# A transformer block: order of transposes and weight loads in the attention head loop, and how many gathers are out at the end

**Profile.** The page is one execution under the profiler, slowest core; times in us unless marked ns, Lnnn a source line. Parts: engine busy times, 40 slices in busy tenths (PEclk is TensorE's granted clock), DMA queues, the critical chain, the costliest instruction groups (busy, mean ns, idle before and its releaser), DMA issues.

```text
span 2116.2 us, 33069 instructions
## 1 busy us (share of the span) xinstructions
PE 2006.9 (95%) x9863; PEld 1503.0 (71%) x9865; DVE 1394.5 (66%) x3219; ACT 1103.7 (52%) x1638; POOL 382.9 (18%) x393
## 2 busy tenths in 40 slices
PE   6899999999999999999999999899999999999978
PEld 3677766777667677767776676667887778777767
DVE  7687676786686767866867877656554853333367
ACT  4476666675675756656756757542334134444311
POOL 5211010110110110101101101434000222222364
PEclk9999999999999999999999999999999999999999
DMA  6488787788878877877888788896432079999665
GB/s 214 85 161 161 155 163 158 155 168 161 168 154 161 170 157 149 169 159 153 166 159 168 155 168 166 183 199 190 146 100 66 1 227 296 318 302 317 212 189 169
DMA packets 932173, 366.06 MB, mean 173 GB/s; under 512 B 754800, under 2 KB 885920, under 8 KB 932128
## 3 DMA queue, kind: packets, MB, share of 16 engines
q1 hardware_dynamic: 921888, 331.93, 69.6%
q0 software_dynamic: 10240, 33.56, 5.1%
HBM read 138.86 MB, written 41.94 MB: 85 GB/s over the span
## 4 chain that ended last, share of the span: by engine, by line
PE 60%; SPq 11%; DVE 10%; DMA 6%; issue 5%; ACT 5%; POOL 2%; another core or an unknown queue 1%; DVEq 0%; ACTq 0%; POOLq 0%
SPq L472 8%; PE gen L1572 8%; PE gen L1574 8%; PE gen L1573 8%; PE strip L1572 5%; PE strip L1574 5%; PE strip L1573 5%; PE strip L1868 5%; PE pv L1572 4%; PE pv L1574 4%; PE pv L1573 4%; DMA pT<-p_lo 2%; PE strip L1875 2%; ACT p_hi L861 2%; ACT exps L852 2%
## 5 line engine op out<-in xcount | busy, mean ns | idle before, releaser
L1179 DVE SCALAR_TENSOR_TENSOR p_lo<-exps,rinv,p_hi 128x512 f16<-128x512 f32 (+3 forms) x256 | 390.9, 1553 | 64.3 <-ACT p_hi L861 63.7
L852 ACT ACTIVATE exps<-exps,nbias 128x128 f32<-128x128 f32 (+15 forms) x256 | 306.9, 1200 | 164.0 <-DVE nbias L1165 164.0
L861 ACT ACTIVATE p_hi<-exps,rinv 128x512 f16<-128x512 f32 (+3 forms) x256 | 334.7, 1353 | 86.9 <-DMA pT<-p_lo 55.6
L1155 DVE TENSOR_SCALAR_CACHE_REDUCE exps<-strip 128x512 f32<-128x512 f32 x384 | 253.1, 687 | 150.6 <-PE strip L1574 148.2
L1572 PE MATMUL strip<-kT_hi,qT_hi 128*128 128x512 f32 (+3 forms) x640 | 241.2, 377 | 43.6 <-DVE kT_lo L1127 37.3
L1573 PE MATMUL strip<-kT_lo,qT_hi 128*128 128x512 f32 (+3 forms) x640 | 237.8, 372 | 0.0
L1574 PE MATMUL strip<-kT_hi,qT_lo 128*128 128x512 f32 (+3 forms) x640 | 237.6, 371 | 0.0
L1572 PE MATMUL pv<-pT,v 128*128 128x512 f16 (+3 forms) x640 | 223.1, 349 | 7.8 <-DMA pT<-p_lo 7.8
L709 POOL TENSOR_TENSOR wq_lo<-wq_raw,wq_hi 128x512 fp32r<-128x512 f32 x16 | 20.6, 1291 | 1117.8 <-ACT wq_hi L831 1117.8
L1573 PE MATMUL pv<-pT,v 128*128 128x512 f16 (+3 forms) x640 | 222.6, 348 | 0.0
L1574 PE MATMUL pv<-pT,v 128*128 128x512 f16 (+3 forms) x640 | 219.5, 348 | 0.0
(11 more groups left out here) (236 smaller groups left out, 4289.8 us busy)
## 6 DMA issues: line engine op xcount, KB each, us to landing
at_dram<-at_f SPq DMA_DIRECT2D x64, 256.0 KB, 2.6
wg_sb<-in_L_ffn_Wg SPq DMA_DIRECT2D x64, 256.0 KB
wu_sb<-in_L_ffn_Wu SPq DMA_DIRECT2D x64, 256.0 KB
wd_sb<-in_L_ffn_Wd SPq DMA_DIRECT2D x64, 256.0 KB
yb_dram<-yb SPq DMA_DIRECT2D x64, 256.0 KB
a_f<-at_dram SPq DMA_DIRECT2D x58, 256.0 KB, 2.9
pT<-p_hi SPq DMA_TRANSPOSE x320, 3.4
pT<-p_lo SPq DMA_TRANSPOSE x320, 3.3
```

The source lines that it names most:

```text
L852: nc.scalar.activation(row, row, ACT.Exp, bias=nbias[:, t:t + 1], accum_out=rsum[:, t:t + 1]).then_inc(row_probs, 1)
L861: nc.scalar.activation(p_hi16[:, 0:j + 1, t, :], row, ACT.Copy, scale=rinv[:, t:t + 1]).then_inc(p_hi, 1)
L1155: nc.vector.tensor_scalar(exps[:, t, 512 * ch:512 * ch + w], strip[u % STRIPS][:, 0:w], SCALE, None, ALU.mult, ALU.max, accum_out=cmax[:, ...
L1179: nc.vector.scalar_tensor_tensor(p_lo16[:, 0:j + 1, t, :], row, rinv[:, t:t + 1], p_hi16[:, 0:j + 1, t, :], ALU.mult, ALU.subtract).then_i ...
```

**Starting point.**

| | before |
|---|---|
| median of 3 runs | 2116.16 us (2114.26 to 2117.55) |
| profiled execution | 2118.04 us, span 2116.2 us |
| TensorE busy | 2006.9 us, 95% |
| VectorE busy | 1394.5 us, 66% |
| ScalarE busy | 1103.7 us, 52% |
| GpSimd busy | 382.9 us, 18% |
| DMA, hardware queue | 69.6% of 16 engines |
| chain that ended last | PE 60%, SyncE's queue 11%, DVE 10%, DMA 6%, issue 5%, ACT 5% |

**Computes.**

```python
q = jnp.einsum('bpm,hmd->bphd', h, Q_w) + Q_b            # k, v alike
logits = jnp.einsum('bqhd,bkhd->bhqk', q, k) / math.sqrt(d_head)
logits = jnp.where(causal_mask, NEG, logits)
scores = jax.nn.softmax(logits, axis=-1)
attn = jnp.einsum('bhqk,bkhd->bqhd', scores, v)
x = x + ga * (jnp.einsum('bqhd,hdm->bqm', attn, O_w) + O_b)
...
xb = zeros.at[eid, pos].set(flat[tok], mode='drop')      # tokens to experts
yb = jnp.einsum('ech,ehd->ecd', silu(xb @ Wg) * (xb @ Wu), Wd)
y = yb[eid, pos] * w                                     # back to tokens
out = zeros.at[tok].add(y) + shared_experts(flat)
x = x + gb * out
```

**Modification.** In the second block's stage (j = 1) the transpose of the block's values moves from the end of the stage before to behind the two transposes of the first rows' `p_hi`. The weight loads of the next head move from ahead of that stage to behind its last transposes; in the last head the loads of the output projection's weights move alike. Each gather gets a semaphore of its own, waits for the gather three before it, and is waited for one by one where VectorE adds it.

```diff
-        GATHS = 4
+        GATHS, GATHERS_OUT = 4, 3
...
-        g_landed = [sem(f"g_landed{i}") for i in range(GATHS)]
+        g_landed = [[sem(f"g_landed{i}_{k}") for k in range(TOPK)] for i in range(GATHS)]
...
                 for g in range(j + 1):
                     wait_alone(pv_group, slot_free(groups_before(j) + g, h))
                     turn_pair(h, j, 0, g, 0)
+                if j == 1:
+                    turn_values(h, 1, h)
                 wait_alone(p_lo, h * NT + (TB * j + 2))
                 for g in range(min(j + 1, QB - 1)):
                     turn_pair(h, j, 0, g, 1)
...
                 turn_first_rows(h, j)
                 turn_last_rows(h, j)
+                if j == 1:
+                    load_weights(h)
                 if prev is not None:
                     store_at(*prev)
-                if nxt is not None and nxt[1] > 0:
+                if nxt is not None and nxt[1] > 1:
                     turn_values(*nxt, nxt[0])
 
             stage(0, 0, None, (0, 1))
             with sp.Fori(0, H - 1) as h:
-                load_weights(h)
                 for hh, j, prev, nxt in stages(h, False):
                     stage(hh, j, prev, nxt)
...
-            for hd in range(0, 3):
+            turn_first_rows(H - 1, 1)
+            turn_last_rows(H - 1, 1)
+            for hd in range(6):
                 load_wo(hd)
-            turn_first_rows(H - 1, 1)
-            for hd in range(3, 6):
-                load_wo(hd)
-            turn_last_rows(H - 1, 1)
             store_at(H - 1, 0)
...
                 for k in range(TOPK):
-                    if k == TOPK // 2 and t >= 1:
-                        pool.wait_ge(g_landed[(t - 1) % GATHS], 16 * TOPK * ((t - 1) // GATHS + 1))
+                    n = t * TOPK + k - GATHERS_OUT
+                    if n >= 0:
+                        pool.wait_ge(g_landed[n // TOPK % GATHS][n % TOPK], 16 * (n // (TOPK * GATHS) + 1))
                     nc.gpsimd.indirect_dma_start(
                         out=gath[t % GATHS][:, k, :], out_offset=None, in_=yb_dram,
                         in_offset=bass.IndirectOffsetOnAxis(ap=slot_u[:, t, k:k + 1], axis=0)
-                    ).then_inc(g_landed[t % GATHS], 16)
+                    ).then_inc(g_landed[t % GATHS][k], 16)
...
                 for t in COMBINE[step]:
-                    dve.wait_ge(g_landed[t % GATHS], (t // GATHS + 1) * 16 * TOPK)
                     for k in range(TOPK):
+                        dve.wait_ge(g_landed[t % GATHS][k], (t // GATHS + 1) * 16)
```

**Predicted.** The prediction took TensorE to bound the head loop, with one large wait a head; 33 us of waiting plus 7 us of clock, 40 us off 2116, gave 2076 us, 8 in 10 between 2058 and 2100.

**After the run.** Run time went down by 1.6%.

| | before | after |
|---|---|---|
| median | 2115.6 us (2114.26 to 2117.55, 4 runs) | 2080.95 us (2076.47 to 2083.81, 4 runs) |
| ratio to before, 95% interval | | 0.9838 (0.9820 to 0.9856) |
| span of the profiled execution | 2116.2 us | 2077.7 us |
| TensorE busy | 2006.9 us, 95% | 1998.1 us, 96% |
| chain that ended last: PE, SyncE's queue | 60%, 11% | 81%, 4% |

The account below looks back on a forecast made before the run.

Parts of the forecast that it names:

- The queue gives back 3.5 us a head: Head loop, SyncE's queue: upper transposes start near 754.1 instead of 758.91, making everything behind an estimated 3.5 us earlier per head.
- 33 us of waiting and 7 us of clock: Head loop: of TensorE's 37.3 us waiting for the next keys' low part, 33 go; 7 more from the clock behind.
- The weights aren't due for a stage: Weight loads moved later in SyncE's queue: not needed for a stage, so no cost was counted.
- Nothing for the gathers: Kernel's end: each gather waits for the third before it; 18 us should hide behind the last shared products, nothing counted.
- The strongest way to the other side: Values' later turn holds up the third block's: 15 heads each 1.5 us longer, gathers' 18 us show, 2156 us; slower 0.07.

**Why the prediction was right.**

The main cause of the 35 us is the order of SyncE's queue in the head loop. The queue waited for the second block's values and then issued three weight loads, while two transposes whose probabilities were finished stood behind; everything up to the next block's keys came late, and TensorE waited 2.4 us in fourteen of the loop's fifteen heads. With the values' transpose moved behind those two, and nothing else changed, the loop fell from 1240.50 to 1193.37 us and TensorE was busy in all of it; with the whole change it took 1193.40 us.

- **The queue gives back 3.5 us a head.** Right: the time between the same two writes of probabilities fell by 3.85 us (20.74 to 16.89) in the two heads compared, more than the wait of 2.4 us, so TensorE's own work became the limit, as forecast.
- **33 us of waiting and 7 us of clock.** The mechanism was right and both terms were a little small. The prediction took 37.3 us for one wait a head, but 3.8 us of it stood in the last head, behind the loop. In the loop 35.84 us of idle TensorE went, 33.5 of them in these waits, and 11.26 us of busy time for the same products, 47.1 us in all. Of the 11.26 us an estimate from the granted clock puts 8.5 behind five of the fourteen waits, 1.7 us each, where the clock was 0.57 to 0.66 over 4 to 5 us; in one of these stretches it stood at 0.50 for 2 us, the lower of its two levels (1.2 of 2.4 GHz). Behind the other nine it stayed at 1.00. Another 1.0 us at the loop's start was a fallen clock that belongs to an earlier wait, and the last 1.8 us stay open. The Trainium skill says of this clock that the throttled state is the default, and activity releases it (TensorE: Matmul & The Clock Gate, "What's actually happening"); the trace agrees with the 0.50 behind a wait, with 0.71 and 0.82 around the wait of 8.0 us in the last head, and with 1.00 in a loop without idle time.
- **The weights aren't due for a stage**, so moving their loads was counted as free. True for the loop, where it cost nothing, but this was the step that failed: the output projection's loads, which move the same way behind the loop, were put at nothing without a reason. Three of the six wait for GpSimd to split the weights in their buffers, 13.4 us in the queue; with later loads it is 16.4 us, against 5.1 us before. A store stood behind them, ScalarE's next write into the stored buffer behind the store, and the next keys behind that: TensorE waited 8.0 us where it had waited 3.8. The stretch of the last head grew from 98.7 to 108.2 us; with those six loads put back it took 93.64 us and the kernel 2067.15 us.
- **Nothing for the gathers.** The prediction let some 18 us of new waits hide behind the last products. Right in size: in the changed kernel GpSimd waits 15.4 us for gathers, 4.5 before, and VectorE 10.5 us, and the gathers' part alone measured 2116.74 us against 2114.71 us, ratio 1.0013 (1.0000 to 1.0027).

So the total came out near the forecast, 2080.95 for 2076 us, in part by luck, through two errors of opposite sign: the loop gave 47 us where 40 were counted, and the last head took 9.5 us where none was. The strongest way to the other side, the third block's values held up by the buffer that they share, didn't happen: TensorE had no idle time left in the loop.

The two moves in the loop are not additive. With the values moved alone the kernel took 2066.98 us, with the weight loads moved alone 2075.79 us, against 2114.71 us before; 48 and 39 us, where 47 us are all there is in the loop. With the values behind the transposes, the weight loads are issued while the queue waits for the probabilities in any case: in one head of that kernel they are out by 648.58 us, and the probabilities are done at 650.98. So the weight loads' move added nothing to the values' move in the loop, and behind it its counterpart cost 13.8 us.

What stays open: from the last store of the attention to the first gather the profiles differ by up to 5 us for the same work (566.2 us before, 568.7 us after, 571.1 us with the values moved alone). No run was made on that, and nothing is put down to the change there.

**What to carry to other kernels.**

In a queue that issues in order, put each wait behind the work that is ready before it, and look first for waits on something that nobody needs soon. A wait of an engine at its limit prices such a move: count the wait, and the clock behind it. When a move is repeated outside the loop, price it there again: a load that waits for its buffer to be consumed holds up whatever stands behind it, and the store that looks least urgent may be what frees the next buffer.

**What the runs showed of the hardware.**

- The length of a wait did not tell whether the clock fell. Of fourteen waits of TensorE in the loop of the kernel before, five (2.27 to 2.49 us) were followed by stretches of 4 to 5 us with a granted clock of 0.57 to 0.66, and nine (2.26 to 2.49 us) by 1.00. The five cost an estimated 8.5 us beside 33.5 us of waiting, a quarter on top. With the weight loads moved alone, waits of at most 0.6 us a head stood in the loop, and the clock was 1.00.
- A wait labelled "issue" can be a wait for a store: ScalarE's 8.22 us ended 3.83 us behind the issue of the store whose buffer it writes, which the profile gives 3.8 us to land. The Trainium skill calls ScalarE's order of execution strict first in, first out (Perfetto Trace Analysis, "Per-engine timelines"); the trace agrees: the parts of the next queries and keys follow at 1323.37 and 1323.93, right behind the write at 1322.69.
- GpSimd's split of one head's weights took 3.4, 3.4 and 4.9 us for the first three, while VectorE was writing `p_lo`, and 1.9 us for each of the next three, while VectorE was idle. It lengthened the queue's wait in the last head; that VectorE's work is the cause was not tested.
- Three gathers under way instead of up to six cost little: with that part alone GpSimd's waits for gathers rose from 4.5 to 16.5 us, and the time by 0.13% (interval 0 to 0.27%).
